# C factors repeated over a chunk's partitions by a DRAM buffer and a repeating load

## The edit

Before, GpSimd multiplied each token's C values with a 0/1 table and so spread them over a diagonal (`c_diag`, 128x2048 in two instructions for a head and image), TensorE multiplied this by the 0/1 matrix `same_chunk` in four products of 128x512, and VectorE multiplied `decay` with the four results in PSUM. Now the C columns of the loaded rows (8 KB for a chunk) are stored in a small DRAM buffer, and four loads for a head and image bring each chunk's 8 KB to all its 32 partitions, 1 MB in all, into a part of `rows_sb` that is unused at that time. VectorE multiplies `decay` with it in two instructions of 128x1024, reading it with a stride of 64 elements. The semaphores that guard `rows_sb` are extended accordingly. All of the product with C now stands in step 1 of VectorE; half of it stood in step 0.

Shared definitions and SyncE:

```diff
-B_CB, B_SUM, B_VT, B_H, B_Y, B_USES = 0, 4, 5, 7, 8, 12
+B_SUM, B_VT, B_H, B_Y, B_USES = 0, 1, 3, 4, 8
...
+        c_rep = rows[:, 2 * (N + 4):2 * (N + 4) + Q * G * S]
...
-        c_diag = wide[:, :].rearrange("p (s g q) -> p s g q", s=S, g=G)
...
+            def store_c(b, h):
+
+                sp.wait_ge(s_xp[h], (b + 1) * 16)
+                after(sp, s_crep[h], b * CT * 16)
+                sp.dma_start(t["c_rows"][h, :, :], xp[:, h, :, DH + 1 + S:ROW]).then_inc(s_cst1[h], 16)
+
+            def repeat_c(b, h):
+
+                after(sp, s_ctime, b * NH + h)
+                sp.wait_ge(s_cst1[h], (b + 1) * 16)
+                for n in range(CT):
+                    src = t["c_rows"][h, n * Q:(n + 1) * Q, :].rearrange("q r -> (q r)")
+                    sp.dma_start(c_rep[n * Q:(n + 1) * Q, :], src.partition_broadcast(Q)).then_inc(s_crep[h], 16)
+
             def front(a, b, c):
                 if a is not None and not (isinstance(a, int) and a == NB - 1):
                     load_xa(a + 1)
+                if b is not None:
+                    for h in range(NH):
+                        store_c(b, h)
+                    repeat_c(b, 0)
...
             def mix(a0, b, c):
                 if b is not None:
+                    repeat_c(b, 1)
                     store_y(b, 0)
```

TensorE, and ScalarE's `tail` (GpSimd waits for `s_ctime` in the same way ahead of its scatters):

```diff
-                if step in (0, 1):
-                    pe.wait_ge(s_cdiag, hb * 2 + step + 1)
-                    for q in (2 * step, 2 * step + 1):
-                        use = B_CB + q
-                        after(pe, *b_free(hb, use))
-                        nc.tensor.matmul(b_ps[use % B_BANKS][:, :], same_chunk,
-                                         c_diag[:, 2 * q:2 * q + 2, :, :].rearrange("p s g q -> p (s g q)"),
-                                         start=True, stop=True).then_inc(b_ready, 1)
-                elif step == 2:
+                if step == 2:
...
                 if a is not None:
+                    if b is not None:
+                        act.wait_ge(s_ctime, (b + 1) * NH)
                     rows_of(0)
```

VectorE:

```diff
-            def times_c(hb, q):
-                use = B_CB + q
-                dve.wait_ge(b_ready, hb * B_USES + use + 1)
-                part = decay[:, 2 * q:2 * q + 2, :].rearrange("p s n -> p (s n)")
-                V.tensor_tensor(part, part, b_ps[use % B_BANKS][:, :], ALU.mult).then_inc(b_out[use % B_BANKS], 1)
+            def times_c(b, h):
+
+                dve.wait_ge(s_crep[h], (b + 1) * CT * 16)
+                part = decay[:, :, :].rearrange("p s (g q) -> p s g q", g=G)
+                c_all = c_rep[:, :].rearrange("p (q g s) -> p s g q", q=Q, g=G)
+                for g in range(0, G, G // 2):
+                    ins = V.tensor_tensor(part[:, :, g:g + G // 2, :], part[:, :, g:g + G // 2, :], c_all[:, :, g:g + G // 2, :], ALU.mult)
+                ins.then_inc(s_ctime, 1)
...
+                elif step == 1:
                     dve.wait_ge(s_wend, hb + 1)
-                    times_c(hb, 0)
-                    times_c(hb, 1)
-                elif step == 1:
-                    times_c(hb, 2)
-                    times_c(hb, 3)
-                    for use in (B_CB + S // 2 - 2, B_CB + S // 2 - 1):
-                        dve.wait_ge(*b_done(hb, use))
+                    times_c(b, h)
+                    dve.wait_ge(s_ctime, hb + 1)
```

GpSimd:

```diff
-            def spread_c(b, h):
...
-                after(pool, b_ready, hb * B_USES)
-                ct = xp[:, h, :, DH + 1 + S:ROW].rearrange("p g s -> p s g")
-                for q in range(2):
-                    part = slice(q * (S // 2), (q + 1) * (S // 2))
-                    nc.gpsimd.tensor_tensor(c_diag[:, part, :, :], ct[:, part, :].unsqueeze(3).broadcast_to((P, S // 2, G, Q)),
-                                            tl_eq.unsqueeze(1).unsqueeze(1).broadcast_to((P, S // 2, G, Q)), ALU.mult).then_inc(s_cdiag, 1)
-
             def front(a, b, c):
                 if c is not None:
                     gather(c, 0)
                     normalise(c)
-                if b is not None:
-                    spread_c(b, 0)
...
-                elif step == LAST_STEP and h == 0:
-                    spread_c(b, 1)
```

More of the change, by code:

```diff
@@ L54 @@
 _at = 0
-for _name, _w in (("ident", P), ("after_u", P), ("upto_t", P), ("same_chunk", P), ("tl_upto", Q), ("tl_eq", Q),
+for _name, _w in (("ident", P), ("after_u", P), ("upto_t", P), ("tl_upto", Q),
                   ("own_chunk", GJ * CJ), ("pick_chunk", G * NCH), ("later_chunk", NJ * P), ("before_c", NCH),
@@ L78, in constants @@
     put("upto_t", same & (lane[:, None] <= lane[None, :]))
-    put("same_chunk", same)
     put("tl_upto", lane[:, None] <= np.arange(Q)[None, :])
-    put("tl_eq", lane[:, None] == np.arange(Q)[None, :])
     put("own_chunk", (CT * np.arange(GJ)[None, :, None] + chunk[:, None, None]) == np.arange(CJ)[None, None, :])
@@ L154, in k @@
             return cst[:, lo:hi]
-        ident, after_u, upto_t, same_chunk = k("ident"), k("after_u"), k("upto_t"), k("same_chunk")
-        tl_upto, tl_eq = k("tl_upto"), k("tl_eq")
+        ident, after_u, upto_t, tl_upto = k("ident"), k("after_u"), k("upto_t"), k("tl_upto")
         own_chunk = k("own_chunk").rearrange("p (g c) -> p g c", g=GJ)
@@ L288, in build @@
         s_drhs = sem("s_drhs")
-        s_cdiag = sem("s_cdiag")
+        s_cst1 = [sem(f"s_cst1{h}") for h in range(NH)]
+        s_crep = [sem(f"s_crep{h}") for h in range(NH)]
+        s_ctime = sem("s_ctime")
         s_vsc = sem("s_vsc")
@@ L610, in scan_step @@
                     nc.tensor.matmul(hp[:, DH:2 * DH], lt[:, 2, :], s_sb[:, 1, :], start=False, stop=True).then_inc(b_ready, 1)
-                else:
+                elif step == LAST_STEP:
                     for q in range(G // 2):
@@ L1421, in scan_step @@
                     pool.wait_ge(s_vin, hb + 1)
-                    pool.wait_ge(b_ready, hb * B_USES + B_CB + S // 2)
+                    if h == 0:
+                        pool.wait_ge(a_ready, (b + 1) * A_USES + (A_DBCT if not last_batch(b) else 0))
+                    after(pool, b_ready, hb * B_USES)
                     spread_chunks(v_wide, v_in[:, h, :, :]).then_inc(s_vwide, 1)
@@ L1459, in tail @@
                         pool.wait_ge(s_ia, a + 1)
+                    if b is not None:
+                        pool.wait_ge(s_ctime, (b + 1) * NH)
                     for g in range(G // 2):
@@ L1505 @@
     t["rows"] = nc.dram_tensor("rows", (NB * NH * N, ROW), F32, kind="Internal").ap()
+    t["c_rows"] = nc.dram_tensor("c_rows", (NH, P, G * S), F32, kind="Internal").ap()
     t["scores"] = nc.dram_tensor("scores", (NH * G, P), F32, kind="Internal").ap()
```

## What the kernel has to compute

```python
def _selective_scan(x, dt, A, Bt, Ct, D):
    # x:(B,H,Dh,N) dt:(B,H,N) A:(H,S) Bt,Ct:(B,H,S,N), here H=2, Dh=256, N=1024, S=8
    dA = jnp.exp(dt[:, :, None, :] * A[None, :, :, None])
    dB = dt[:, :, None, :] * Bt
    def step(h, inp):
        dA_t, dB_t, x_t, C_t = inp
        h = dA_t[:, :, None, :] * h + dB_t[:, :, None, :] * x_t[..., None]
        y_t = jnp.einsum('bhds,bhs->bhd', h, C_t)
        return (h, y_t)
    ...
    return jnp.moveaxis(ys, 0, -1) + D[None, :, None, None] * x

def reference(x, ...):
    x = x + _L0_conv_ref(_gn(x), ...)   # in-projection, conv, scan in a permuted order, gate, out-projection
    x = x + _L1_conv_ref(_gn(x), ...)   # 512x512 product
    return x
```

## The kernel as it stood

| what | value |
|---|---|
| median of three runs | 1626.51 us (1623.7 to 1626.57) |
| span of the profiled execution | 1623.3 us |
| PE busy | 1372.9 us (85%) |
| DVE / ACT / POOL busy | 832.2 / 710.6 / 551.7 us |
| mean DMA rate | 79 GB/s, 127.62 MB moved |
| granted clock of TensorE, mean | 0.930 |
| DVE L1125, the three others of the iteration shown below | 0.81, 0.82, 0.81 us |

### Its profile

The page is one execution under the profiler, slowest core; times in us unless marked ns, Lnnn a source line. Parts: engine busy times, 40 slices in busy tenths (PEclk is TensorE's granted clock), DMA queues, the critical chain, the costliest instruction groups (busy, mean ns, idle before and its releaser), DMA issues. The chain is left out here.

```text
span 1623.3 us, 16591 instructions
## 1 busy us (share of the span) xinstructions
PE 1372.9 (85%) x5645; PEld 714.3 (44%) x5645; DVE 832.2 (51%) x1249; ACT 710.6 (44%) x950; POOL 551.7 (34%) x587
## 2 busy tenths in 40 slices
PE   0645674999989998999899998999899978988996
PEld 0222441454535553555445453555355534544442
DVE  4854562736465555554474646545564335354223
ACT  3233332632762465433563375345553344334223
POOL 0032337330833146321732164313633073214200
PEclk9877777999999999999999999999999997998997
DMA  5203007010531026000611035001601060104001
GB/s 206 78 30 132 26 7 242 17 52 1 173 146 52 1 81 237 20 32 9 239 68 52 0 124 193 26 26 57 209 7 46 4 235 28 52 0 156 26 1 52
DMA packets 63457, 127.62 MB, mean 79 GB/s; under 512 B 7840, under 2 KB 40624, under 8 KB 63280
## 3 DMA queue, kind: packets, MB, share of 16 engines
q1 hardware_dynamic: 49680, 92.26, 16.1%
q0 software_dynamic: 12288, 34.68, 6.5%
q10 hardware_dynamic: 1440, 0.05, 0.1%
HBM read 75.51 MB, written 51.45 MB: 78 GB/s over the span
## 5 line engine op out<-in xcount | busy, mean ns | idle before, releaser
L656 PE MATMUL c_ps<-u,out_w 128*128 128x512 f32 x512 | 225.1, 596 | 9.1 <-DVE u L1253 9.1
L510 PE MATMUL c_ps<-xn,in_w 128*128 128x512 f16 x512 | 197.3, 385 | 14.0 <-DVE xn L1119 14.0
L511 PE MATMUL c_ps<-xn,in_w 128*128 128x512 f16 x512 | 197.6, 386 | 0.0
L512 PE MATMUL c_ps<-xn,in_w 128*128 128x512 f16 x512 | 197.3, 385 | 0.0
L510 PE MATMUL a_ps<-decay,in_w 128*128 128x512 f16 x256 | 106.9, 418 | 79.4 <-ACT rows_sb L789 69.0
L1445 POOL DMA_INDIRECT rows<-rows_sb,idx_a x128 | 139.7, 1092 | 36.8 <-issue 30.5
L656 PEld LDWEIGHTS c_ps<-u,out_w 128*128 128x128 f32 x512 | 96.1, 190 | 127.3 <-issue 114.7
L869 ACT ACTIVATE rt<-c_ps,out_b 128x512 f32<-128x512 f32 x64 | 44.0, 687 | 239.0 <-PE c_ps L656 239.0
L1340 POOL TENSOR_TENSOR rs<-gv,cst 128x4 f32<-128x4 f32 (+1 forms) x11 | 14.7, 1332 | 391.9 <-DVE gv L1060 381.0
L1366 POOL DMA_INDIRECT yg<-y_rows,idx_c x128 | 127.4, 995 | 38.0 <-issue 37.2
L1261 DVE TENSOR_TENSOR x<-x,rt 128x512 f32<-128x512 f32 x64 | 44.3, 693 | 161.7 <-ACT rt L869 161.7
(11 more groups left out here) (188 smaller groups left out, 2593.2 us busy)
## 6 DMA issues: line engine op xcount, KB each, us to landing
xp<-rows SPq DMA_DIRECT2D x16, 1092.0 KB, 7.6
xa<-in_x SPq DMA_DIRECT2D x8, 2048.0 KB, 10.5
y_rows<-xp SPq DMA_DIRECT2D x16, 1024.0 KB, 4.5
x<-in_x SPq DMA_DIRECT2D x32, 512.0 KB, 4.5
out<-x SPq DMA_DIRECT2D x32, 512.0 KB, 3.0
xn<-in_in_w SPq DMA_DIRECT2D x1, 2048.0 KB, 7.6
rows<-rows_sb,idx_a POOLq DMA_INDIRECT x128, 2.6
yg<-y_rows,idx_c POOLq DMA_INDIRECT x128, 2.9
```

The costliest lines, as they stand in the source:

```text
L510: nc.tensor.matmul(out, w[:, 0, kt, cols], hi[kt], start=kt == 0, stop=False)
L511: nc.tensor.matmul(out, w[:, 0, kt, cols], lo[kt], start=False, stop=False)
L512: mm = nc.tensor.matmul(out, w[:, 1, kt, cols], hi[kt], start=False, stop=kt == KT - 1)
L656: mm = nc.tensor.matmul(c_ps[c_bank(use)][:, :], out_w[:, kt, m * P:(m + 1) * P], u[:, kt, :], start=kt == 0, stop=kt == KT - 1)
```

## Measured

The edit saved 2.3% of the run time.

The kernel went from 1626.14 us (median of 4 runs, 1623.7 to 1626.57) to 1588.07 us (median of 4, 1584.78 to 1589.7): 38 us less, a ratio of 0.9765 with a 95% interval of 0.9748 to 0.9783. The profiled executions have spans of 1623.3 and 1585.5 us.

What follows compares the result with a forecast made beforehand. TensorE was taken to bound the mixing part, most of its 67.2 us of removed work turning into a wait on ScalarE. 2.0 and 2.4 us gave 4.4 an iteration, 31 us over about seven: 1597 us, between 1574 and 1618.

Steps and rivals of the forecast that it cites:

- The bound that keeps most of the 61.6 us: TensorE's slot 2 waits for ScalarE's gate of slot 1; by this alone 0.7 and 1.4 us won in the halves.
- The bound moves in the first half: Without GpSimd's spread stretching VectorE's scaling (2.45 us, 0.81 elsewhere), convolution, exponentials and gate end 2.4 us sooner.
- the 0.7 plus the 2.4: First half: 0.7 us won up to the old gate's end, and 2.4 us from the gate ending sooner without the spread.
- the 1.4 us forecast: Second half: slot 2, starting at 897.87, can move up only to the gate's end at 896.50 us.
- the strongest way to be slower: TensorE's new waits lower the clock, VectorE's strided product costs 1 us more, link matmuls wait: 1636 us.
- 16 times 2.5: The loss in the strongest way to end slower, set against 31 us of gain, giving 1636 us.
- 4.4 us an iteration over seven: Mixing part: 2.0 us an iteration from the gate bound with 2.4 from its move, about seven full iterations, 31 us.
- its price of about 2.6 us: VectorE's product with C was to cost the same as before for a head and image, and not be the limit.
- The loads beside the rest: The 1 MB loads of C were to run beside work that does not wait for them.

## Review

### Why the prediction was right

I forecast a gain of 31 us, most of TensorE's removed work turning into a wait for ScalarE; 38 came. The mixing part of an iteration has two halves, one for each head of the scan; below, the first half is measured from the decay-sum matmul to head 0's state sums and the second from there to head 1's. Image 1 is the first whose scan runs, image 8 the last. The "spread" is GpSimd's writing of C over a diagonal, in two instructions for a head and image; the "products" are the four that TensorE made from it; the "gate" is the ScalarE activation `gt` of slot 1.

**Main cause.** The larger part of the gain of 38 us came from taking GpSimd's spread away, and the smaller from TensorE's 61.6 us of removed work. With the spread put back alone, and its result unused, the changed kernel took 1616.7 us instead of 1588.1, 28.6 more; with the four products put back alone on TensorE it took 1602.3, 14.2 more. The profiled executions have the same order with a smaller distance, 23.2 and 18.9 us. Read from the side of before (1625.1 us in those runs), the new route of C with the spread kept gave 8.4 us and with the products kept 22.8, and without both about 37. The two removals help each other, and the first half of an iteration shows how: it takes 23.6 us with both, 23.0 with the spread alone, where ScalarE's gate comes late, 22.0 with the products alone, where TensorE is busy for all of it, and 20.5 with neither.

**The bound that keeps most of the 61.6 us.** I said that TensorE's slot 2 needs the PSUM bank that ScalarE's gate activation of slot 1 empties, that this activation ends at 843.86 and 896.50 us while slot 2 starts at 844.52 and 897.87, and that therefore only 0.7 and 1.4 us are won in the two halves by that alone. Right: after the change slot 2 starts within 0.1 us of the gate's end, TensorE waits 27.0 us for it in 14 halves (1.87 to 2.02 us each), and with the spread in place the first half without products takes 23.0 us where it took 23.6 with them. With four of the eight exponentials ahead of the gate left out, the wait fell to 4.8 us and the kernel to 1558.6 us, so ScalarE's work ahead of the gate is what TensorE waits for. The exponentials are 3.28 us of it in the first half. Two table loads of 1.28 us, one ahead of the exponentials and one between them and the gate, stand in the same chain in both halves; together, at 2.56 us, they are longer than the wait of 1.9, but no run took one out.

**The bound moves in the first half.** I said that the spread stretches a VectorE scaling of 0.81 us to 2.45 and a small operation ahead of it, and that without it the gate ends 2.4 us sooner. Right: they take 0.80 and 0.21 us after, and with the spread back 2.45 and 1.72 again. The first half fell from 23.6 to 20.5 us, 3.1, which is the 0.7 plus the 2.4. With the spread back, the small one ends 0.1 us after the first of the two spread instructions and the scaling 0.55 us after the second. The VectorE instruction between them, of 0.27 us and also with two inputs from SBUF, is not stretched; there it is GpSimd that is late, 2.15 us for the second spread instruction, where one with no such VectorE instruction beside it takes 1.97. The Trainium skill, page "SBUF — State Buffer", section "Who interferes with whom", says that a VectorE instruction with two SBUF inputs contends with a GpSimd instruction that reads SBUF, that one on both port pairs, which tensor_scalar can be, contends with GpSimd too, and that whoever issues first keeps the shared pair while the other blocks. The trace agrees, by the ends and durations just given. What the forecast had too small is the spread's worth in all. I gave it 2.4 us in each of seven iterations, 17 together. It was 28.6 us between the medians and 23.2 between the profiles, and there 3.3 came from two falls of the clock in first halves and 4.8 from image 1.

**The second half won less than the 1.4 us forecast.** In images 2 to 7 it takes 53.35 us before and 52.05 after in three of six, but 53.73 to 53.80 in the other three. This is a part of the strongest way to be slower that I had named: TensorE's new waits make the granted clock fall each time, the strided product costs 1 us more, and the link matmuls wait for it. The clock fell after some of the waits; the product did become 1.3 us longer, but nothing waited for it (below). Two second halves after:

```profile
828.85:880.89 52.04, 49.48 (x207) 28.23 (x206) 26.44 (x31) 19.52 (x30) 13.26 (x13) 1.00 0.21 60
1000.50:1054.23 53.73, 51.17 (x207) 28.69 (x206) 28.09 (x32) 19.52 (x30) 13.25 (x13) 0.97 0.21 59
```

The timeline of TensorE in the second of them shows where:

```profile
1046.92 0.39 PE L528 MATMUL c_ps<-xn,in_w 128*128 128x512 f16 x1 [1.96 <-ACT gt L860]
...
1047.79 0.63 PE L529 MATMUL c_ps<-xn,in_w 128*128 128x512 f16 x1
```

```profile
1046.92:1054.23 7.31, 7.31 (x28) 3.38 (x29) 6.45 (x5) 2.68 (x4) 2.60 (x3) 0.77 0.00 0
```

After the wait of 1.96 us eight matmuls take 0.59 to 0.64 us each, then the rest 0.38 again; the mean granted clock from the end of the wait to the end of the half (1046.92 to 1054.23) is 0.77, against 1.00 in the other half, so it stood at the lower of the two levels, 2.4 and 1.2 GHz, for a part of it. It happened after 3 of the 14 waits in this profile and cost 1.7 us each time, not 16 times 2.5. The kernel before, the one with the products back and the one with half of the exponentials, in which TensorE waits for the gate at slot 2 for 0.43 us at most, show no such second half in images 2 to 7.

**The sum.** Forecast were 4.4 us an iteration over seven, 31 us in all, and 1597 us (31 off the 1626.5 of before would have been 1595.5); measured were 38 and 1588.1. In the profiles the seven iterations gave 26.6 us: 18.0 in the first halves of images 2 to 7, 2.6 in their second halves, 6.0 in image 8. So the terms that I added up were 4 us too large, as the falls of the clock took 5, and what lay outside them gave 11.2; that the total came so near owes something to these two misses having opposite signs. Outside lies image 1, which was not among the seven iterations: it gave 7.7 us. Its scan runs with no third image beside it, so TensorE, GpSimd and VectorE wait for each other there; a product of before stood 9.5 us behind VectorE. Its two halves fell from 57.1 to 38.2 us, but the rest of its period grew by 11.3, so most of that was lost again. With the spread back image 1 is 4.8 us longer, with products that wait for no other engine it is not longer, so the products' work is not what it lost. What gave the other 2.9 us was not separated. A further 3.5 us lie in the stretches between and at the ends; no run here isolates them.

**VectorE's product was mis-sized.** I said that it keeps its price of about 2.6 us for a head and image. It takes 3.9: the instruction of 1024 elements reads C at a stride of 64 elements and takes 1.96 us. Read without the stride it takes 1.21, which makes 2.4 for a head and image, so the stride is the cause. The Trainium skill, page "SBUF — State Buffer", section "Door 1: The DMA port swizzle", notes that each access which crosses to a new 16-byte line of SBUF pays a penalty. The runs here agree in that 64 float32 elements are 256 bytes and cost a factor of 1.6; smaller strides were not measured. It cost the kernel nothing in images 2 to 8, where the halves kept their length without the stride.

**The loads beside the rest.** That the 1 MB loads hold nobody up was right as far as the trace shows: VectorE's product has 0.0 us of idle time ahead of it. What the new traffic costs other transfers was not measured by a run of its own: the kernel moves 144.86 MB where it moved 127.62, and SyncE, which issues the loads in order with other transfers, stands 32.8 us in seven waits for a store of C to land.

### What to carry to other kernels

Work taken off a busy engine is worth only the distance to the next event that engine needs; read it from the timeline, as the end of the instruction that frees its next buffer, before the busy time is summed. A helper engine with much idle time can still cost the critical path if it runs beside VectorE: look for VectorE instructions of one form with two durations, and at what GpSimd does during the long ones. And a wait of 2 us opened on TensorE can cost almost as much again in clock (1.7 us here, after 3 waits of 14), so a removed piece of work may be worth less than its distance, and removing the wait more.

### What the hardware showed beyond expectation

- Waits of TensorE of nearly one length (1.86 to 2.02 us), with the same work around them, were followed by a fall of the granted clock in some cases and not in others: 3 of 14 in the kernel after, and 3 of 14 again with VectorE's product read without a stride. After the waits of 0.27 to 0.43 us with half of the exponentials left out the second halves of images 2 to 7 all lie within 0.1 us (50.45 to 50.53).
- A VectorE instruction on 32x64 elements took 1.72 us beside a GpSimd instruction and 0.21 without, one on 128x1024 took 2.45 instead of 0.80: what each lost, 1.5 and 1.65 us, is near what was left of the GpSimd instruction and does not follow VectorE's size.
- Storing 32 KB as runs of 32 bytes lands after a median of 10.2 us from its issue, longer than one of the 256 KB loads that read it back repeated (4.6 us). In what part the store waits behind other transfers of its queue was not separated.
